# First sage layer begun with its neighbour sums, its first adjacency loads issued in the block before; last stores, low halves and gelu table moved in the tail

## What was changed

`between` gets a step `adj_begins` at the end of SyncE's and of ScalarE's program: wait for `ctx_done` and for all scatters, then load adjacency group 0 (SyncE) or 1 (ScalarE) of layer 0's tile 0. GpSimd itself no longer waits for the scatters. For this the five groups of the adjacency get places in `big`, shared by all layers, in place of tiles of their own; `rd` and the attention's scratch `free` get tiles of their own. In layer 0 SyncE loads groups 2 to 4, then `extra`, then `rd`. TensorE begins with tile 0's neighbour sums; after the fifth group come the ends' 50 products (`ends`, now into bank 4 and not 6), the own term (`itself`) and then the fold. ScalarE and VectorE take the ends' high and low rows after the tile's attention steps. Tiles 0 and 1 of layer 0 are written out, the loop runs over the rest. In the tail, `tail.rr` moves from `qT` to a part of `yn`, and the last tile's four stores move from the end of layer 2 to the start of `ffn_chosen`. There, ScalarE's first instruction is a gelu of one column, and VectorE makes the low halves of the first group (`low0`).

```diff
 def place_cells(nc, c, dram, pool, first, last, made=None):
-    if last == L:
-        for b in range(PB):
-            pool.wait_ge(c.placed[b], 16 * WP * len(range(b, L // WP, PB)))
...
+        def adj_begins(queue, n):
+            queue.wait_ge(ctx_done, 1)
+            for b in range(PB):
+                queue.wait_ge(c.placed[b], 16 * WP * len(range(b, L // WP, PB)))
+            load_adj(queue, dram, w.adj, w.adj_in, 0, n)
...
+                adj_begins(sp, 0)
...
+                adj_begins(act, 1)
...
+def load_adj(sp, dram, adj, adj_in, t, g):
+    rows = dram.adj[B * (NB // SG) * g:B * (NB // SG) * (g + 1), cols(t)]
+    for p in HALVES:
+        sp.dma_start(adj[g][p], rows.rearrange("(j p) d -> p j d", p=B)[p]).then_inc(adj_in[g], 16)
...
-                if layer == 0:
+                for g in range(2 if old else 0, SG):
+                    load(0, g)
+                if old:
                     with nc.allow_non_contiguous_dma(reason="a column for each run"):
                         sp.dma_start(extra, dram.adj[0:N, NP:NP + B].rearrange("(j p) d -> p j d", p=B)).then_inc(extra_in, 16)
-                    sp.dma_start(w.rd, dram.rdeg.partition_broadcast(P)).then_inc(rd_in, 16)
-                for g in range(SG):
-                    load(0, g)
+                    sp.dma_start(w.rd[:], dram.rdeg.partition_broadcast(P)).then_inc(rd_in, 16)
...
-                store_rows(NT - 1)
...
+                def ends():
+                    pe.wait_ge(extra_in, 16) if old else pe.wait_ge(zl_out, NB)
+                    for j in range(NB):
+                        for z in (zh, zl):
+                            ins = mm(ps[4][0:B, 0:D], extra[:, j, :], z[:, j, :], start=(j == 0 and z is zh), stop=(j == NB - 1 and z is zl))
+                    ins.then_inc(extra_done, 1)
...
+                        if late and g == SG - 1:
+                            ends()
+                            itself(t)
                         if g == SG - 1:
                             pe.wait_ge(zl_out, NB - old + 1)
...
-                    with pe.Fori(0, NT // 2) as i:
+                    if old:
+                        tile(0, 0, True)
+                        tile(1, 1)
+                    with pe.Fori(1 if old else 0, NT // 2) as i:
...
+            @block.sync
+            def _(sp):
+                store_rows_of(sp, dram, tail, NT - 1, *tail.last_rows)
...
+                for m in range(M1):
+                    dve.wait_ge(g1, m + 1)
+                    v.tensor_tensor(hl[:, 0, m, 0:wide(0)], hid[:, m, 0:wide(0)], hh[:, 0, m, 0:wide(0)], ALU.subtract).then_inc(low0, 1)
...
-                    pe.wait_ge(low, M1 * (g + 1))
+                    pe.wait_ge(low if g else low0, M1 * max(g, 1))
...
+                nc.scalar.activation(warm[:], c.eps5[0:B, 0:1], ACT.Gelu_apprx_tanh)
                 highs(0)
...
-                            act.wait_ge(low, n - M1 + 1)
+                            act.wait_ge(low if g >= 2 else low0, n - M1 + 1 - M1 * (g >= 2))
...
-                    for m in range(M1):
+                    for m in range(M1 if g else 0):
```

More of the change, by code:

```diff
@@ L40 @@
 WP, PB = 8, 4
+SG = 5
 JOINED = 56
@@ L1165, in _, with between @@
                 tile(NT, 3)
-def between(nc, c, w, z, rows, staged, qT, ctx, loads, beside):
+def between(nc, c, dram, w, z, rows, staged, qT, ctx, loads, beside):
     H = HEADS1 * HD1
@@ L1474, in sage @@
         zh, zl = z
-        adj = [s.sb(f"adj{g}", [B, JG, T], F16) for g in range(SG)]
+        adj = w.adj
         u = s.sb("u", [P, KH, T])
@@ L1480, in sage @@
         old = NB if layer == 0 else 0
-        adj_in = [s.sem(f"adj_in{g}") for g in range(SG)]
+        adj_in = w.adj_in if layer == 0 else [s.sem(f"adj_in{g}") for g in range(SG)]
         adj_used, high = s.sem("adj_used"), s.sem("high")
@@ L1582, in rows, with itself, tile @@
                     ins.then_inc(row_turned, 1)
-                def tile(t, b):
+                def itself(t):
+                    pe.wait_ge(own, DVE_N * t + 1)
+                    for h in range(KH):
+                        ins = product3(nc, ps[6 + h][:, 0:T], [parts(w.gr, k, half(h)) for k in range(KH)],
+                                       [(c.yh[:, k, cols(t)], c.yl[:, k, cols(t)]) for k in range(KH)])
+                    ins.then_inc(own_done, 1)
+                def tile(t, b, late=False):
                     for g in range(SG):
@@ L1604, in tile @@
                             attention(t, g)
-                    pe.wait_ge(own, DVE_N * t + 1)
-                    for h in range(KH):
-                        ins = product3(nc, ps[6 + h][:, 0:T], [parts(w.gr, k, half(h)) for k in range(KH)],
-                                       [(c.yh[:, k, cols(t)], c.yl[:, k, cols(t)]) for k in range(KH)])
-                    ins.then_inc(own_done, 1)
+                    if not late:
+                        itself(t)
                 if tail:
@@ L1682, in tile @@
                         dve.sem_inc(mown, 1)
+                    if late:
+                        z_ends()
+                        dve.wait_ge(rd_in, 16)
                     step.turn(t, DVE_N)
@@ L1736, in _ @@
                 else:
-                    with dve.Fori(0, NT // 2) as i:
+                    if old:
+                        tile(0, 0, True)
+                        tile(1, 1)
+                    with dve.Fori(1 if old else 0, NT // 2) as i:
                         for b in range(2):
```

94 lines of the change are left out of this document (52 added, 42 removed).

## The computation

```python
edge_index = jnp.stack([src, dst])
# ... first layer (edge maxima, attention, mixture of experts) ...
xn = _layernorm(x, axis=-1)
x = x + _L1_gnn_ref(xn, edge_index, ...) + _L1_mix_ref(xn[None], ...)[0]
x = x + _L1_ffn_ref(_layernorm(x, axis=-1)[None], ...)[0]

def _sage_conv(x, src, dst, Wl, bl, Wr, num_nodes):
    agg = segment_sum(x[src], dst)
    mean = agg / jnp.maximum(deg, 1.0)[:, None]
    return mean @ Wl.T + bl + x @ Wr.T
# _L1_gnn_ref: conv, relu, conv, relu, conv
# _L1_ffn_ref: weights = x @ wr + br; top k; gelu(x_sel @ w1 + b1) @ w2 + b2, times weights, set at the rows; + x
```

## Where the time went without the edit

| | us |
|---|---|
| median of 3 runs | 2143.66 (2143.13 to 2148.64) |
| profiled execution | 2143.48 |
| its span | 2141.7 |
| TensorE busy | 1633.4 (76%) |
| VectorE busy | 1209.6 (56%) |
| GpSimd busy | 1120.6 (52%) |
| ScalarE busy | 550.3 (26%) |

### Profiler output for the unedited kernel

How to read it: one execution, slowest core, us unless ns; L and a number is a source line. 1 busy time by engine, 2 the same in 40 slices (tenths; PEclk the granted TensorE clock), 3 DMA queues, 4 the chain that set the end, 5 groups by cost and what they waited for, 6 DMA issues and landing times. The chain is left out here.

```text
span 2141.7 us, 24015 instructions
## 1 busy us (share of the span) xinstructions
PE 1633.4 (76%) x7942; PEld 973.9 (45%) x7942; DVE 1209.6 (56%) x2735; ACT 550.3 (26%) x851; POOL 1120.6 (52%) x890
## 2 busy tenths in 40 slices
PE   7994655354634685999999967649998998999277
PEld 6971222121211463555555446525556556555155
DVE  6877867666776455777777755414553213344611
ACT  4001111101100124666666634301111001000042
POOL 0768888888886787888888878710000000000065
PEclk9556878687776666999999977769999999999589
DMA  6356788878787522221112010054423454475121
GB/s 182 81 138 178 212 223 220 221 217 223 212 220 194 127 55 42 36 35 32 35 31 35 5 41 2 2 127 107 108 70 85 125 130 114 119 188 145 53 66 28
DMA packets 200467, 239.11 MB, mean 112 GB/s; under 512 B 69342, under 2 KB 177257, under 8 KB 195121
## 3 DMA queue, kind: packets, MB, share of 16 engines
q1 hardware_dynamic: 128463, 177.63, 31.6%
q0 software_dynamic: 71920, 60.43, 12.6%
HBM read 150.80 MB, written 86.24 MB: 111 GB/s over the span
## 5 line engine op out<-in xcount | busy, mean ns | idle before, releaser
L717 POOL DMA_INDIRECT adjacency<-all_cell_val,all_cell_idx x400 | 529.7, 1324 | 132.5 <-issue 121.3
L283 POOL DMA_INDIRECT edge_ring<-b_rows,all_src_idx x400 | 495.9, 1240 | 186.7 <-issue 170.2
L1593 PE MATMUL bank<-sage_adj,w_zh 125*128 125x448 f16 x1050 | 370.1, 352 | 0.4 <-DMA sage_adj<-adjacency 0.4
L1593 PE MATMUL bank<-sage_adj,w_zl 125*128 125x448 f16 x1050 | 369.9, 352 | 0.0
L1939 POOL DMA_INDIRECT ffn_rows<-x_rows,ffn_idx x13 | 15.8, 1214 | 639.5 <-DVE ffn_idx L1828 635.8
L537 DVE SCALAR_TENSOR_TENSOR edge_ring<-edge_ring,w_keep 125x256 f32<-125x256 f32 x399 | 192.7, 483 | 129.1 <-DMA edge_ring<-b_rows,all_src_idx 108.4
L1089 ACT ACTIVATE bank<-bank,w_shift,w_scale 128x448 f32<-128x448 f32 x224 | 146.9, 696 | 76.8 <-PE bank L730 76.8
L1593 PEld LDWEIGHTS bank<-sage_adj,w_zl 125*128 125x128 f16 x1050 | 102.7, 98 | 99.2 <-issue 5.8
L1593 PEld LDWEIGHTS bank<-sage_adj,w_zh 125*128 125x128 f16 x1050 | 102.6, 98 | 97.9 <-issue 3.9
L692 DVE SCALAR_TENSOR_TENSOR edge_junk<-bank,all_key_c,all_later 125x400 f16<-125x400 f32 x232 | 145.5, 627 | 0.0
L730 PE MATMUL bank<-all_yn,w_W1h 128*128 (+1 forms) x448 | 122.8, 356 | 11.9 <-DVEq L1125 11.9
(11 more groups left out here) (463 smaller groups left out, 3173.4 us busy)
## 6 DMA issues: line engine op xcount, KB each, us to landing
sage_adj<-adjacency SPq DMA_DIRECT2D x105, 490.0 KB
run_max<-edge_ring SPq DMA_DIRECT2D x40, 1120.0 KB
adjacency<-edge_zero SPq DMA_DIRECT2D x25, 714.0 KB
experts_gb<-gate_rows SPq DMA_DIRECT2D x56, 224.0 KB, 3.3
edge_ring<-b_rows,all_src_idx POOLq DMA_INDIRECT x400, 6.7
adjacency<-all_cell_val,all_cell_idx POOLq DMA_INDIRECT x400, 2.7
sage_adj<-adjacency SPq DMA_DIRECT2D x105, 56.9 KB
run_max<-edge_ring SPq DMA_DIRECT2D x40, 130.0 KB
```

The costliest lines, as they stand in the source:

```text
L283: nc.gpsimd.indirect_dma_start(ring[:, k % RING, :], None, dram.rows[:, :], bass.IndirectOffsetOnAxis(ap=c.src_idx[:, k:k + 1], axis=0)).t ...
L717: nc.gpsimd.indirect_dma_start(dram.adj_flat, bass.IndirectOffsetOnAxis(ap=c.cell_idx[:, k:k + 1], axis=0), c.cell_val[:, k:k + 1], None). ...
L1593: ins = mm(ps[4 * b + h][:, 0:T], z[:, g * JG + j, half(h)], adj[g][:, j, :], start=(g == 0 and j == 0 and z is zh), stop=False)
```

## Forecast, written ahead of the run

The prediction took TensorE's late layer start, the last stores' issue and the FFN's first down-product wait as bounds. 12.1 + 4.5 + 4.4 + 2.5 = 23.5 us off 2143.48 gave 2120.0, or 2120.2 beside the median; range 2115.8 to 2126.0.

## Timing with the edit

New time over old: 0.9898, so faster.

The changed kernel takes 2123.45 us (median; 2120.49 to 2125.89) beside 2145.35 us for the kernel before (2143.13 to 2148.64): ratio 0.9898, 95% interval 0.9879 to 0.9917. Forecast was 2120.2, range 2115.8 to 2126.0. So the kernel is faster by 19 to 22 us; the forecast said 23.5.

A forecast was written before the change was run, and what follows sets the result against it.

The forecast's parts named there:

- the signs named as making the prediction wrong: TensorE waiting for a DMA between groups of tile 0 or 1, or for `extra`; first down product at 0.50.
- First loads out of `between`: Seam before the first sage layer: early group loads move TensorE's start from 1421.26 to 1409.2, gaining 12.1 us.
- Neighbour sums first, ends later: First layer, tile 0: same TensorE work reordered, with `extra`, `rd` and tile 1's loads hidden; costed at 0.
- Unrolled tiles and moved places: First layer: tiles 0 and 1 written out, other SBUF places, bank 4 for the ends; costed at 0.
- Stores into the next block: Seam between last sage layer and `ffn_chosen`: VectorE's end replaces the stores' issue as last event, gaining 4.5 us.
- Low halves on VectorE: FFN start: first down product's wait goes, 4.4 us; the clock staying at 1.00 saves 2.5 us more.
- Table: FFN start: gelu table loaded early, before the first gelu; worth 0.1 us, not counted.
- A: Rival: prefetch starts or signals only with the new block, or groups 1 and 2 come late; 2125 us, chance 0.10.
- B: Rival: the FFN's first down product still runs at clock 0.50, 2.5 us less gain; 2122.7 us, chance 0.08.
- C: Rival: `extra`, `rd` or tile 1 is late in the first layer; taken as 2127 us, chance 0.09.
- D: Rival: slower than before, tiles 0 and 1 fed late with TensorE's clock staying at 0.50; 2174 us, chance 0.03.
- E: Rival: more gain, group 0 goes ahead alone and the block ends 1.5 us earlier; 2117 us, chance 0.12.

The follow-up runs named there:

- e1: Changed kernel with the old order of work (`extra` and run ends' products first), early loads kept: 2134.58 us, ratio 0.995.
- e2: Changed kernel without loads in the block ahead, GpSimd waiting for its scatters again, neighbour sums still first: 2127.25 us, ratio 0.991.
- the six: Six profiled kernels with the changed kernel's first layer, itself and its repeat included; mean start 9.48 us after the last scatter begins.
- e5: Changed kernel with adjacency groups 0 and 1 both issued by SyncE, none by ScalarE: 2124.92 us, ratio 0.9906.
- e3: Changed kernel with the last rows' four stores back at the end of the third layer: 2125.55 us, ratio 0.9911.
- e4: Changed kernel with group 0's eight low halves back on GpSimd, behind its 13 gathers: 2129.5 us, ratio 0.9926.
- e6: Changed kernel without the early gelu that loads the table: 2121.79 us, ratio 0.9883.
- e7: Changed kernel with 18 unused products on TensorE ahead of its wait for group 0: 2122.72 us, ratio 0.9898.
- e0_after: The changed kernel itself, unedited, measured and profiled again: 2126.92 us, ratio 0.9911.
- e8: Changed kernel with unused products on TensorE ahead of group 0, at the first two sage layers' ends and in FFN waits: 2116.97 us, ratio 0.9856.

## Review

### Why the prediction held, point by point

The number came out near, and none of the signs named as making the prediction wrong appeared. But one reason in it was wrong, and it is luck that this does not show in the number: the two edits that it took for one are both in the change.

1. *First loads out of `between`, 12.1 us forecast.* The first layer gained 216.67 − 205.7 = 11.0 us, but the reason named for it was wrong in its weights. The step took the old wait for `extra` away and put the early loads' landing in its place, and booked the whole difference under the loads. `e1` and `e2` split it: order 10.1, loads 0.8, loads without order 0.1. With only the early loads, as in `e1`, this step's price would have missed by 12 us. TensorE's start after the scatter was 9.08 to 9.85 us in the six, mean 9.48, forecast 1409.2 − 1401.2 = 8.0, so of 12.1 us the start brought 10.6 (and its first neighbour product stood at 1411.26, past the 1408 to 1410 named as a sign). The rest is mostly the landing: group 0 needed 6.76 us in the mean (6.49 in the first profile) from issue to product and not 5.4 (1403.8 to 1409.2). The choice between 5.2 us (shared) and 3.4 (alone) went the right way: sharing is what `e5` shows. But both were taken too short by over 1 us; alone it is 4.79. Behind the start, half clock over more of the work cost 0.9 us in the mean (4.8 us of it beside 3.1), and 1.3 us of other time are gone, most of it the three short waits: 10.6 − 0.9 + 1.3 = 11.0.

2. *Neighbour sums first, ends later: 0.* Right as to the moved work: no wait in front of the ends or of tile 1, tile 1 starts 1444.21 − 1411.26 = 32.95 us after tile 0 ("about 33"). This zero is the edit that carried the gain; a zero for the moved work is not a zero for the wait that left with it. What holds SyncE was read wrongly. The forecast gave the 9.46 us to the table. In `e1`, where groups stand behind the narrow load, the groups' issue takes 14.42 us and the table's 0.38: SyncE is held at whatever it issues next behind `extra`, table or group. It cost nothing in the changed kernel, since tile 1's loads went out at 1426.7 and were wanted at 1444.2.

3. *Unrolled tiles and moved places: 0.* No gap came up there. TensorE's two waits for VectorE in the kernel before (0.23 and 0.19 us) are gone; which of the edits took them away no run separates.

4. *Stores into the next block: 4.5.* Measured 4.67, and 4.77 by `e3`; no cost in E.

5. *Low halves on VectorE: 4.4 + 2.5.* F fell by 5.7 us in the first profile and by 4.0 to 7.1 over the eight with this code there (31.89 to 35.03). `e4`, undoing it, gives 4.4 to 5.8. Both mechanisms were there: the down product stands right behind the up product, at 1.00. What was mis-sized is the second term. "With the gap gone the clock should stay at 1.00" looked at one rest only. TensorE also rests 2.44 us for the low halves of x just ahead, in the kernel before as well, and in the first profile its clock was low there instead: 0.59 from 2040.2 to 2043.5, so two up products took 3.9 us (2040.17 to 2044.06), not 2.6. The down products of 2.5 us were saved and 1.3 were given back one step earlier.

6. *Table: 0.1, not counted.* Measured 0 by `e6`.

In G the forecast was "as long as before". It was 1.64 us longer in the first profile, and `e1`, `e2`, `e3` and `e7` have 64.4: a level, no effect of the change. The prediction read the kernel before as having "next to no gap" from 2066 on and so passed over the rest that this level goes with:

```profile
2098.60 0.39 PE L730 MATMUL bank<-ffn_xh,all_yn 128*128 128x500 f16 x1 [2.21 <-DVE ffn_xl L1834]
```

The same holds for B and C (0.75 and 1.30 in the first profile, 0.6 and 0.3 *less* in `e0_after`). So the 23.5 us shrink to 11.0 + 4.7 + 4.0 to 7.1 = 19.7 to 22.8, close to what the two comparisons show (21.9 and 19.2). Of the rivals, A (the loads do less) was the nearest to what happened to the loads, though not at its price. B did not occur as it was put (the first down product ran at 1.00), but its clock loss came one step earlier in some profiles. C and D did not occur, since nothing was late, nor E.

What stays open: why the last scatter itself begins anywhere from 1398.41 to 1405.93 in these fourteen profiles, which is more than most of the edits are worth, though none of these kernels differs in the stages ahead of it; why the clock falls behind a rest of about 2 us in one execution and not in the next; and what holds SyncE's issue behind the narrow load.

### What to carry to other kernels

When a seam's chain has several things in it, undo them one at a time before crediting one: here a load started early was worth 0.8 us (3.5 once its neighbour no longer shared its way) and a reordering that "moves work only" 10.1, because it changed which transfer the first instruction waits for. Cut every profile at the same events and compare columns; effects of 2 to 5 us were clear there and not to be told in the total. Take the half clock out of a column before comparing: that brought A less its start from between 193.9 and 196.5 us to within 0.05 in thirteen kernels. Look at every rest of TensorE, also at those of 2 us, for the clock behind it, and fill it or remove it, but with no more work than the rest holds.

### What the runs showed of the hardware that was not expected

- One kernel's granted clock differs between executions: behind the seam of layer 1 the half clock lay over 5.9 us of work in the changed kernel's first profile and over 3.2 in `e0_after`, which makes B 185.17 or 183.82. In G it fell behind a rest of 2.2 us in some profiles and not in others.
- Products whose result nobody reads kept the clock up across a seam (1.00 from 1599 to 1613 in `e8`), and the dense parts behind stayed at 1.00.
- Behind the load of 250-byte rows (`extra`), SyncE's next issue takes some 15 us whatever it is: the table's 14.62 to 15.63 in the twelve profiles with the neighbour sums first, and six group loads 14.42 in `e1`, where the table then takes 0.38.
- GpSimd's 13 gathers took 1214 ns each with VectorE's eight subtractions of two operands in SBUF (0.29 us each) beside them, as in the kernel before without them:

```profile
L2002 POOL DMA_INDIRECT ffn_rows<-x_rows,ffn_idx x13 | 15.8, 1214 | 625.0 <-DVE ffn_idx L1887 621.4 <-issue 3.7
```
